# Softmax attention: router row transposes one slot later, scaled rows after GpSimd's second rotation, output products in two halves

**Trace summary.** How to read it: one execution, slowest core, us unless ns; L and a number is a source line. 1 busy time by engine, 2 the same in 40 slices (tenths; PEclk the granted TensorE clock), 3 DMA queues, 4 the chain that set the end, 5 groups by cost and what they waited for, 6 DMA issues and landing times.

```text
span 1101.3 us, 22443 instructions
## 1 busy us (share of the span) xinstructions
PE 910.9 (83%) x6232; PEld 687.2 (62%) x6233; DVE 553.7 (50%) x1734; ACT 413.5 (38%) x1490; POOL 400.4 (36%) x537
## 2 busy tenths in 40 slices
PE   0049989999599999989898998988708999999994
PEld 0038878888477777777676776766505655555562
DVE  4477844555155565565766566565542332332331
ACT  3121211111054445444554454455404444444441
POOL 2146852433322222342534243342361333333333
PEclk9999988999668888888898888888858999999997
DMA  3421244000111111222221211121045223232220
GB/s 98 133 80 53 59 122 175 0 0 0 27 33 28 51 49 50 55 79 59 62 55 44 65 39 34 33 60 29 16 119 191 43 41 45 40 45 42 42 35 4
DMA packets 69120, 61.56 MB, mean 56 GB/s; under 512 B 19476, under 2 KB 64769, under 8 KB 68437
## 3 DMA queue, kind: packets, MB, share of 16 engines
q1 hardware_dynamic: 53109, 48.07, 15.3%
q0 software_dynamic: 14784, 11.86, 6.6%
q10 hardware_dynamic: 1152, 0.80, 0.2%
HBM read 31.98 MB, written 17.26 MB: 45 GB/s over the span
## 4 chain that ended last, share of the span: by engine, by line
PE 47%; DMA 21%; issue 11%; DVE 10%; SPq 5%; POOL 3%; ACTq 1%; POOLq 1%; ACT 1%; DVEq 1%
DMA out<-ys,stream_rows 17%; PE outp L1558 8%; PE proj L1495 7%; PE o_bank L1550 4%; PE sc L1527 4%; PE sc L1393 4%; PE spare_bank L1538 3%; PE o_bank L1439 3%; PE sc L1416 2%; DVE pr L1175 2%; SPq L386 2%; DVE shift L1164 2%; PE misc L1416 1%; SPq L443 1%; PE proj L1504 1%
## 5 line engine op out<-in xcount | busy, mean ns | idle before, releaser
L689 POOL DMA_INDIRECT out<-ys,stream_rows x60 | 92.5, 1542 | 180.0 <-DVE ys L1351 122.2
L786 ACT ACTIVATE pr<-sc,shift 88x88 f32<-88x88 f32 (+1 forms) x384 | 137.3, 366 | 16.4 <-DVE shift L1164 15.6
L798 ACT COPY pT<-spare_bank 88x352 f32<-88x352 f32 x144 | 64.6, 449 | 191.4 <-PE spare_bank L1538 191.2
L1495 PE MATMUL proj<-xrT,w 96*128 96x176 f32 (+1 forms) x512 | 105.3, 356 | 3.7 <-DVE turn_s L1156 3.1
L1155 DVE TENSOR_TENSOR turn_c<-proj,turn 96x352 f32<-96x352 f32 (+1 forms) x64 | 33.5, 524 | 144.0 <-PE proj L1495 140.4
L1164 DVE TENSOR_REDUCE shift<-sc 88x2 f32<-88x176 f32 (+1 forms) x192 | 73.4, 422 | 49.4 <-PE sc L1527 44.7
L1558 PE MATMUL outp<-wout,oT 128*88 128x192 f32 x384 | 93.7, 410 | 0.4 <-ACT oT L806 0.4
L1175 DVE TENSOR_TENSOR pr<-pr,rden 88x352 f32<-88x352 f32 x144 | 90.7, 656 | 3.3
L1495 PEld LDWEIGHTS proj<-xrT,w 96*128 96x128 f32 (+1 forms) x512 | 87.1, 205 | 8.3 <-DVE turn_s L1156 4.5
L1351 DVE TENSOR_SCALAR ys<-sc,wv_ 128x192 f32<-128x192 f32 x60 | 25.1, 418 | 128.1 <-DMA out<-ys,stream_rows 127.6
L596 POOL TENSOR_TENSOR rot<-turn_c,turn_s 96x176 f32<-96x176 f32 (+1 forms) x64 | 36.7, 573 | 145.0 <-DVE turn_s L1156 77.8
(11 more groups left out here) (215 smaller groups left out, 1830.0 us busy)
## 6 DMA issues: line engine op xcount, KB each, us to landing
qT<-rot SPq DMA_DIRECT2D x384, 22.0 KB, 1.8
stream_rows<-rows_d SPq DMA_DIRECT2D x60, 98.0 KB, 1.9
wgu<-in_wgu SPq DMA_DIRECT2D x9, 576.0 KB, 4.0
wdn<-in_wdn SPq DMA_DIRECT2D x2, 2304.0 KB, 11.1
kT<-rot SPq DMA_DIRECT2D x192, 22.0 KB, 1.8
X<-in_x SPq DMA_DIRECT2D x4, 750.0 KB
wgu<-in_wgu SPq DMA_DIRECT2D x1, 2304.0 KB, 13.1
all_scores<-scores_d SPq DMA_DIRECT2D x4, 488.3 KB
```

The costliest lines, as they stand in the source:

```text
L689: pool.indirect_dma_start(out=out.rearrange("b t d -> (b t) d"), out_offset=bass.IndirectOffsetOnAxis(ap=xg[:, slot, D:D + 1].bitcast(I32) ...
L786: ins = act.activation(pr[:, s % 2, e, m * w:(m + 1) * w], sc3[0:T, (2 * s + e) % 3, m * w:(m + 1) * w], ACT.Exp, bias=shift[:, s % 2, e, ...
L798: act.copy(pT[:, PBUF[q], :], PT2[0:T, 0:2 * S]).then_inc(s_pT, 1)
L1495: ins = pe.matmul(proj[0:w, half * S:(half + 1) * S], w3[:, c, half * (NKV * QW + KW) + lo:half * (NKV * QW + KW) + lo + w], xrT[:, u, c, ...
```

**Old kernel.**

| what | value |
|---|---|
| time, median of 3 runs | 1118.84 us (1102.24 to 1120.12) |
| profiled execution, its own time | 1103.08 us |
| its span in the trace | 1101.3 us |
| TensorE matmul busy | 910.9 us (83%) |
| VectorE busy | 553.7 us (50%) |
| ScalarE busy | 413.5 us (38%) |
| GpSimd busy | 400.4 us (36%) |
| mean granted TensorE clock | 0.897 of full speed |
| granted clock, 460 to 480 us / 480 to 500 us / 520 to 540 us | 1.00 / 0.83 / 1.00 |
| busy in 480 to 500 us: TensorE / VectorE / ScalarE / GpSimd | 18.67 / 10.54 / 8.29 / 3.85 us |

**Computes.**

```
def attention(x, w_qkv, w_out):
    qkv = x @ w_qkv
    q, k, v = jnp.split(qkv, [NQ * HD, (NQ + NKV) * HD], axis=-1)
    ...
    q = apply_rope(q, cos, sin)
    k = apply_rope(k, cos, sin)
    ...
    scores = jnp.einsum('bhqd,bhkd->bhqk', q, k) / jnp.sqrt(jnp.float32(HD))
    scores = jnp.where(causal[None, None], scores, jnp.finfo(scores.dtype).min)
    attn = jax.nn.softmax(scores, axis=-1)
    out = jnp.einsum('bhqk,bhkd->bhqd', attn, v)
    return out.transpose(0, 2, 1, 3).reshape(B, S, NQ * HD) @ w_out

h = x + attention(rms_norm(x, norm1_w), w_qkv, w_out)      # D = 192, NQ = 12, NKV = 3, HD = 64
moe_in = rms_norm(h, norm2_w).reshape(B * S, HID)
out = h + moe_ffn(moe_in, w_router, w_gate_up, w_down).reshape(B, S, HID)
# moe_ffn: logits = x2d @ w_router; top 2 of softmax; experts; weighted sum
```

**Modification.**

`transpose_m`, `mT_copy`, `route`, `logit_copy`, `count` and `put` each move one slot later. `rms_rows` moves from behind GpSimd's fourth rotation to behind its second. Each output product, six accumulating matmuls, is issued as three and three in neighbouring slots (0 and 1, 3 and 4). The router's parts on VectorE are spread over other slots accordingly.

```diff
@@ GpSimd, batch
                 if nxt is not None:
                     rotate(nxt, 1)
+                if nxt2 is not None:
+                    rms_rows(nxt2)
                 if group is not None and half:
                     dispatch(group, gu, 2)
...
                     rotate(nxt, 3)
-                if nxt2 is not None:
-                    rms_rows(nxt2)
                 if prev is not None:
                     norm3(prev)
                     stream(prev, 1)
@@ ScalarE, batch
-                    if s == 1 and prev2 is not None:
+                    if s == 2 and prev2 is not None:
                         mT_copy(prev2)
...
-                    if s == 0 and weights is not None:
+                    if s == 1 and weights is not None:
                         weight_exp(weights)
...
-                    if s == 2 and prev2 is not None:
+                    if s == 3 and prev2 is not None:
                         logit_copy(prev2, u, group)
-                    if s == 3 and prev2 is not None:
+                    if s == 4 and prev2 is not None:
                         put(prev2, u, gu, turn)
@@ VectorE, batch
-                    if group is not None and u == 0 and s in (0, 4, 5):
-                        router(group, gu, {0: 3, 4: 4, 5: 5}[s])
-                    if group is not None and u == 1 and s >= 3:
-                        router(group, gu, s - 3)
+                    if group is not None and u == 0 and s <= 1:
+                        router(group, gu, s + 2)
+                    if group is not None and u == 0 and s == 5:
+                        router(group, gu, 4)
+                        router(group, gu, 5)
+                    if group is not None and u == 1 and s >= 4:
+                        router(group, gu, s - 4)
...
@@ TensorE
-            def output2(b, j):
-                pe.wait_ge(s_oT, NPU * b + NKV * (j + 1))
-                wait(pe, s_h2, 2 * b + j)
-                for m in range(6):
+            def output2(b, j, part):
+                if part == 0:
+                    pe.wait_ge(s_oT, NPU * b + NKV * (j + 1))
+                    wait(pe, s_h2, 2 * b + j)
+                for m in range(3 * part, 3 * part + 3):
                     ins = pe.matmul(OUT2, oT[:, j, m, :], wout[:, m, :], start=m == 0, stop=m == 5)
-                ins.then_inc(s_wo, 1)
+                if part:
+                    ins.then_inc(s_wo, 1)
...
-                    if s == 1 and prev2 is not None:
+                    if s == 2 and prev2 is not None:
                         transpose_m(prev2)
...
-                    if s == 1 and prev is not None:
-                        output2(prev, 0)
-                    if s == 2 and prev2 is not None:
+                    if s in (0, 1) and prev is not None:
+                        output2(prev, 0, s)
+                    if s in (3, 4) and prev is not None:
+                        output2(prev, 1, s - 3)
+                    if s == 3 and prev2 is not None:
                         route(prev2)
-                    if s == 3 and group is not None:
+                    if s == 4 and group is not None:
                         pe.wait_ge(SM["logit_in"], prev2 + 1)
                         count(group)
-                    if s == 4 and prev is not None:
-                        output2(prev, 1)
...
```

More of the change, by code:

```diff
@@ L1295, in _ @@
             rows3(B - 2)
+            router(NPAIR - 2, 0, 2)
             router(NPAIR - 2, 0, 3)
@@ L1667, in _ @@
             transpose_p(B - 1, 5, 1)
-            output2(B - 1, 0)
+            output2(B - 1, 0, 0)
+            output2(B - 1, 0, 1)
             weigh(B - 1, 1, 4)
@@ L1671, in _ @@
             weigh(B - 1, 1, 5)
-            output2(B - 1, 1)
+            output2(B - 1, 1, 0)
+            output2(B - 1, 1, 1)
             pe.wait_ge(SM["logit_in"], B - 1)
```

**Outcome.** The edit saved 5.3% of the run time.

The changed kernel takes 1042.45 us (median of four runs, 1037.7 to 1047.02) against 1110.54 us of the kernel before in the same comparison: ratio 0.947, interval 0.938 to 0.957. The ratios in this document leave disturbed (slow) runs out, here two of the four of the kernel before, so they are not the quotients of the medians beside them (1042.45 over 1110.54 is 0.939).

A forecast was written before the change was run, and what follows sets the result against it. TensorE, not always fed, was taken to bound the second attention stage. Waits of 32 and 7 us plus 42 us from half clock made 81 us; 65 us were taken off, giving 1053 us, range 1010 to 1095 us.

The forecast's parts named there:

- 81 us: Second attention stage: price of router-row waits, scaled-row waits and half clock over fourteen batches, 32 + 7 + 42 us.
- The 16 us held back: Second attention stage: 65 of 81 us counted, as VectorE's in-order queue releases some slots late and the clock still falls.
- The wait for router rows, 14 x 2.3 = 32 us: Slot 1, once a batch: TensorE stops 2.3 us for VectorE's normalised router rows; fourteen batches make 32 us.
- The half clock behind the stops, 14 x 3 = 42 us: After each stop TensorE runs six us at half clock, losing 3 us; fourteen batches make 42 us.
- The scaled rows, 14 x 0.5 = 7 us: Ahead of a batch's first transposes: TensorE waits 0.5 us for GpSimd's scaled rows; fourteen batches make 7 us.
- a shorter path to the third normalisation: GpSimd: scaled rows come two rotations earlier and leave its path to the third normalisation; no separate price.
- the one that gave the gain to the later transposes and no price to the half products: Transposing a slot later gives VectorE and GpSimd about 5 us; split output products fill slots 0 and 3, unpriced.
- The way to the other side: TensorE's stop only moves, clock still falls, router weights wait for ScalarE: about 1125 us; slower by over 2%, chance 0.07.

**Why the prediction was right in the time, and wrong in the shares of the parts.**

The prediction was 1053 us (1010 to 1095), faster; the kernel takes 1042.45 us, 0.947 of the time before. It had priced waits and half clock at 81 us and took 65 us off, against 64.2 us of span that went. The 16 us held back were a judgement that no row gave, so that the total came so near is in part luck: the waits gave 12 us less than priced, and the parts shared the gain in another way than forecast.

**The main cause** of the gain is that TensorE no longer stops for about 2 us once in every batch of the softmax attention, and so no longer runs at half clock after each stop. In the stage TensorE's idle time fell from 48.0 to 21.3 us, and its time at the 1.2 GHz level from 123.6 us in 16 episodes to 34.3 us in 5. That is 26.7 us and half of 89.3 us, 71.4 us for a span that lost 64.2 us. This holds of the other variants too: the same account runs 2.9 to 8.0 us over the lost span for each of the five other mixes of the change's parts that were faster, and gives -5.3 us where the one that was not lost -1.8 us. Two runs show that the stop itself brings the half clock on: with 16 needless transposes put into the stop, all else in its old order, half clock fell to 90.0 us and the time to 0.986 (0.972 to 0.999); with 8 of them, on a variant that had taken 1.002 of the time before (0.996 to 1.008), the time went to 0.982 (0.972 to 0.992).

The Trainium skill ("TensorE: Matmul & The Clock Gate", section "HAM oscillation — how this bites in real kernels") describes a kernel whose TensorE falls back to the low clock in the wait of every tile, and prices that at the throttled time times one half. By that rule the 89.3 us of half clock that went would be worth 44.7 us, an estimate. The trace shows somewhat less, 38.9 us of busy time, and the measurement decides.

Point by point:

- **The wait for router rows, 14 x 2.3 = 32 us.** Right as to the wait: it was 29.2 us in the stage and is 0.3 us after. Not all of it came back as time, since waits for the exponentials (5.2 us, 1.2 before) and for the queries' DMA (2.8 us) took part of its place. With the scaled rows' the waits were priced at 39 us, and idle time fell by 26.7 us.
- **The half clock behind the stops, 14 x 3 = 42 us.** Right in mechanism and nearly in size: 38.9 us less busy time in the stage, or 44.7 us at a half of the half clock that went. The two sizes that made it up were off in opposite ways: five of sixteen episodes remain, and the old ones were longer than the 6 us read off three windows (123.6 us over 16 is 7.7 us).
- **The scaled rows, 14 x 0.5 = 7 us, and a shorter path to the third normalisation.** Wrong taken alone: with that move alone the kernel took 1.002 of the time before. TensorE's wait for them went, but the stop for the router rows a slot later stayed at 30.3 us. The shorter path was worth nothing, because GpSimd stands 49.6 us at that point for VectorE, and had stood there 47.7 us before the move. Taken out of the whole change the move costs about 9 us by medians (1051.56 against 1042.45 us, the intervals overlap): it pays once the other stop is gone.
- **The step that failed is the one that gave the gain to the later transposes and no price to the half products.** The later transposes alone gave 0.973, the half products alone 0.954, and two of the three parts together, in any pair, gave 0.954 to 0.958. The halves put 1.21 us of real work that is due anyway into slot 0, ahead of the stop, and take it out of the slot behind it: waits for router rows fell from 29.2 to 11.1 us without moving the transposes, and half clock from 123.6 to 55.0 us. With the later transposes alone, TensorE next waited for the exponentials and the scaled rows (8.1 us each).
- **The way to the other side, a stop that only moves to the next wait,** did not come about, though new waits came: score masks for ScalarE's exponentials (5.2 us) on TensorE, and VectorE for the router's exponentials (12.5 us in 7 times between 360 and 740 us). They were small against what went.

What stays open: why the halves do more than fill. In the order of before, 16 needless transposes, 1.38 us together, in the stop left 90.0 us of half clock, and a half product of 1.21 us ahead of it 55.0 us, with as many episodes (7 and 8) but shorter ones. The router rows did not come sooner with the halves: counted from the start of the scaled rows' transposes in slot 0, they were written after 4.72 us, the median of 13 batches, in the kernel before and with half products alone. Whether transposes hold the clock up less than products do, or the emptier slot behind the stop lets it rise sooner, no run here tells. Whether the whole change beats the half products alone by the 15 us that their medians show was not timed side by side.

**What to carry to other kernels.**

Where an in-order engine has a clock that falls after a stop, price a stop at its length plus what the low stretch behind it costs (0.44 of it here, by the product that took 3.91 us in place of 2.18 us), and count the low stretches over the whole stage: here the second was the larger part, 38.9 us of busy time beside 26.7 us of idle time. Before moving the consumer that waits, look for real work from a later slot that can stand ahead of it; splitting one accumulation into two halves gave most of the gain by itself. Gains of parts that mend the same stop don't add, and a removed wait uncovers the next, so time parts alone and in pairs before giving one of them the credit.

**What the runs showed of the hardware that was not expected.**

Needless TensorE work made the kernel faster twice: with 16 transposes a batch, x3249 matmuls in the stage in place of x3026, the stage was 426 us long and not 442 us, at a mean granted clock of 0.90 in place of 0.86. And the granted clock did not fall after every stop: stops for the router rows of 2.1 us on average (29.2 over 14) left 16 episodes of half clock, those of 1.0 us (11.1 over 11) in the run with half products alone left 8, with waits for scaled rows of up to 2.6 us beside them. Work in a low stretch did not take twice as long: an output product took 3.91 us in place of 2.18 us, 1.8 times.
